# The second scan of a slab reads v from SBUF, and ScalarE's copy of v to PSUM stands one exponential later

### What does this kernel compute?

```python
xn = _layernorm(x, axis=-1)
# attn part: 1024 channels, 16 states each
delta = jax.nn.softplus(jnp.einsum('btd,ed->bte', xn, Wd) + bd)
a_pos = jax.nn.softplus(a_log) + 0.0001
def step(state, inp):
    x_t, delta_t = inp
    dt = delta_t[:, :, None]
    a_bar = jnp.exp(-dt * a_pos[None])
    state = a_bar * state + dt * b_param[None] * x_t[:, :, None]
    return (state, state.sum(-1))
y = scan(step)                       # over the tokens
attn = jnp.einsum('btd,ed->bte', y, Wo) + bo
# ffn part
real = xn @ cos(theta + theta_noise)
imag = xn @ sin(phi + phi_noise)
out = x + attn + jnp.sqrt(real * real + imag * imag)
```

### Which lines change?

The condition under which a scan reads v from SBUF goes from state 0 to states 0 and 1; the wait for the copy goes from state 1 to state 2; the copy stands ahead of exponential 4 and not of exponential 3, which puts it behind the eviction of the last slab's y (`y_out`, after exponential 3). Those that wait for the SBUF original to be free wait for one more scan. For the last slab only its first half unit is concerned.

```diff
@@ wait_v
-                e.wait_ge(scan, 16 * unit_of(s) + 1)
+                e.wait_ge(scan, 16 * unit_of(s) + 2)
@@ scan_state
-                if s in BY_POOL and n == 0 and u != 17:
+                if s in BY_POOL and n <= 1 and u != 17:
                     v = xn_slab(s, c0, c1)
-                elif s in BY_POOL and n == 1:
+                elif s in BY_POOL and n == 2:
                     e.wait_ge(vcp, BY_POOL.index(s) + 1)
@@ ScalarE, the loop over units and states
-                    if n == 3 and s in BY_POOL and u != 17:
+                    if n == 4 and s in BY_POOL and u != 17:
                         v_copy(s)
                     abar_exp(u, n)
```

### What does the profiler show before the change?

How to read it: one execution, slowest core, us unless ns; L and a number is a source line. 1 busy time by engine, 2 the same in 40 slices (tenths; PEclk the granted TensorE clock), 3 DMA queues, 4 the chain that set the end, 5 groups by cost and what they waited for, 6 DMA issues and landing times.

```text
span 659.4 us, 7712 instructions; the slowest of 8 cores (653.8 to 659.4 us)
## 1 busy us (share of the span) xinstructions
PE 440.6 (67%) x1784; PEld 178.4 (27%) x1784; DVE 620.6 (94%) x357; ACT 516.0 (78%) x586; POOL 374.1 (57%) x326
## 2 busy tenths in 40 slices
PE   2573554534566686655879666887696979596773
PEld 2451120100122222233323222332242324232321
DVE  4898999999999999999999796999999999999994
ACT  2776889889999999796777776987787887886870
POOL 2765969699766787975443635634253464532310
PEclk9977775665769787786998987999898999999967
DMA  7898046545383135593224231363535341136897
GB/s 230 215 230 260 0 114 190 141 129 159 70 218 96 48 90 167 133 211 77 60 83 110 95 96 65 95 122 71 96 65 96 64 97 64 64 80 96 128 207 207
DMA packets 36300, 79.81 MB, mean 121 GB/s; under 512 B 11424, under 2 KB 11680, under 8 KB 36256
## 3 DMA queue, kind: packets, MB, share of 16 engines
q1 hardware_dynamic: 28480, 56.11, 27.1%
q0 software_dynamic: 7488, 23.07, 22.4%
q10 hardware_dynamic: 288, 0.14, 0.1%
HBM read 68.82 MB, written 23.07 MB: 139 GB/s over the span
## 4 chain that ended last, share of the span: by engine, by line
DVE 29%; ACT 24%; issue 23%; PE 12%; DMA 5%; POOL 4%; DVEq 1%; ACTq 0%; SPq 0%; POOLq 0%
DVE grot L555 26%; ACT abar L696 13%; DMA xh<-xin 4%; PE yp L960 3%; PE F L919 3%; PE F L888 2%; ACT sq L731 2%; PE F L943 2%; PE F L934 2%; POOL sq L1145 1%; ACT cos_bf L722 1%; POOL xh L1150 1%; DMA sq<-xin 1%; ACT sq L736 1%; DVE bn L483 1%
## 5 line engine op out<-in xcount | busy, mean ns | idle before, releaser
L696 ACT ACTIVATE abar<-delta,nega 128x1024 f32<-128x1024 f32 (+1 forms) x288 | 292.2, 1044 | 48.3 <-DVE grot L555 47.1
L555 DVE TENSOR_TENSOR_SCAN grot<-abar,gcar,vps 128x1024 bf16<-128x1024 f32 (+1 forms) x153 | 294.0, 1994 | 13.1 <-ACT abar L696 11.3
L960 PE MATMUL yp<-grot,dgr 128*128 128x512 bf16 x512 | 183.8, 435 | 163.2 <-DVE grot L555 128.4
L555 DVE TENSOR_TENSOR_SCAN grot<-abar,win,vps 128x1024 bf16<-128x1024 f32 (+1 forms) x122 | 257.8, 2183 | 1.8 <-ACT vps L703 1.3
L960 PEld LDWEIGHTS yp<-grot,dgr 128*128 128x128 bf16 x512 | 44.5, 102 | 274.8 <-issue 252.4
L888 PE MATMUL F<-xnbf,wd_bf 128*128 128x512 bf16 x240 | 72.7, 432 | 6.8 <-ACT sq L731 5.3
L1139 POOL TENSOR_TENSOR xh<-xh,bot 128x512 f32<-128x512 f32 x32 | 42.6, 1330 | 49.0 <-DMA xh<-xin 48.9
L1125 POOL COPY gcar<-grot 128x2 bf16<-128x2 bf16 x80 | 25.5, 319 | 74.4 <-DVE grot L555 74.3
L1145 POOL TENSOR_TENSOR sq<-sq 128x512 f32<-128x512 f32 x32 | 43.8, 1370 | 38.2 <-ACT sq L731 38.2
L1150 POOL TENSOR_TENSOR xh<-xh,sq 128x512 f32<-128x512 f32 x32 | 40.6, 1269 | 42.5 <-ACT sq L738 42.4
L919 PE MATMUL F<-cos_bf,xnbf 128*128 128x512 bf16 x176 | 55.2, 445 | 11.0 <-ACT sq L731 8.8
(11 more groups left out here) (134 smaller groups left out, 583.0 us busy)
## 6 DMA issues: line engine op xcount, KB each, us to landing
dgr<-dgm POOLq DMA_DIRECT2D x16, 512.0 KB, 7.2
xh<-xin SPq DMA_DIRECT2D x32, 256.0 KB, 4.5
out<-xh SPq DMA_DIRECT2D x32, 256.0 KB, 2.5
out<-obuf POOLq DMA_DIRECT2D x16, 512.0 KB, 7.2
wo_st<-xin SPq DMA_DIRECT2D x8, 512.0 KB, 11.1
y_st<-xin SPq DMA_DIRECT2D x6, 512.0 KB, 5.7
obuf<-xin SPq DMA_DIRECT2D x5, 512.0 KB, 10.6
xn<-xkeep SPq DMA_DIRECT2D x10, 256.0 KB, 2.9
```

Of the source, the lines that this page charges most:

```text
L555: e.tensor_tensor_scan(out=grot[:, g + c0:g + c1], data0=abar[:, ab + c0:ab + c1], data1=v, initial=first, op0=ALU.mult, op1=ALU.add).then ...
L696: e.activation(out=abar[:, ab + c0:ab + c1], in_=delta[:, par + c0:par + c1], func=AF.Exp, scale=nega[:, dt * NST + n:dt * NST + n + 1]).t ...
L960: t = e.matmul(yp[:, a:a + 512], dgr[:, (s % 2) * 2048 + n * P:(s % 2) * 2048 + (n + 1) * P], grot[:, g + a:g + a + 512], start=(n == 0), ...
```

### What were the times without the change?

| | |
|---|---|
| time, median of 3 runs | 662.97 us (662.17 to 663.67) |
| the profiled execution's own time | 660.98 us |
| span of its slowest core | 659.4 us (eight cores: 653.8 to 659.4) |
| VectorE (DVE) busy | 620.6 us, 94% |
| ScalarE (ACT) busy | 516.0 us, 78% |
| TensorE (PE) busy | 440.6 us, 67% |
| GpSimd (POOL) busy | 374.1 us, 57% |
| VectorE idle ahead of scans, released by an exponential (L696) | 11.3 us, 6 times |
| VectorE idle ahead of scans, released by the copy of v (L703) | 2.5 us, 2 times |

### What happened to the run time?

Run time went up by 1.9%.

The changed kernel takes 675.86 us (median of 5, 674.85 to 678.38) against 662.97 us: a ratio of 1.0193, 95% interval 1.0173 to 1.0214. The forecast was 666.2 us, at most 670.5.

The account below looks back on a forecast made before the run. The prediction took VectorE to bound the kernel and summed 4 us of cost from second SBUF scans less 0.8 us of gain from the later copy, plus 3.2 us, to 666.2 us, range 662.8 to 670.5.

Parts of the forecast that it names:

- The bound: Whole kernel: VectorE bounds it, busy 94% of the span, nearly all in 276 state scans; no work goes away.
- The mechanism of the scans: SBUF scans of v: they and GpSimd operations shut each other out; 2.59 and 2.49 us against 2.323 us from PSUM.
- The size of it: Second SBUF scan in twelve full-length slabs: repeated chance collisions plus GpSimd getting in first cost 4 us in all.
- chance collisions: Second SBUF scans: they meet GpSimd as the first do, 6 x 0.27 + 6 x 0.17 = 2.6 us, perhaps less.
- a wait of 1.1 to 1.3 us: Between the two SBUF scans: a waiting GpSimd operation gets in and the second scan waits, in about three slabs.
- the worst case: GpSimd's 4.52 us operation at 158.80 gets ahead of a second scan, and a 2.35 us one likewise: near 671 us.
- The gain of the copy: ScalarE's copy of v, one exponential later: scan 2 starts about 0.4 us earlier at 160.13 and 573.69 us, gaining 0.8 us.
- The absorption: One of about three slabs where GpSimd gets in: the 1.1 to 1.3 us falls where VectorE waits for ScalarE anyway.
- The hoped-for other side: SBUF scans: VectorE always keeps its turn, only GpSimd is held up; 0.8 us gain kept, 662.0 us; no separate chance given.

### Why was the prediction wrong?

The main cause: with a second scan of each slab on SBUF, VectorE and GpSimd shut each other out. In seven of the twelve full slabs GpSimd got a turn between the two scans, and the SBUF scans took 13.3 us more than the same number of scans on PSUM, against 2.6 us before. With that part of the change alone, and the copy of v where it was, the kernel took 670.4 us, 7.8 us over the kernel before it. When the second SBUF scan was taken back in just those seven slabs, the cost was gone (660.45 us, against 660.72 us for the kernel before on that chip). The second cause is the place of the copy: it brought the rest, 670.4 to 675.9 us.

**The bound.** The prediction held that VectorE bounds the kernel. Right: it is busy 94% in both, and its longer scans and waits (14.6 us) make up nearly all of the 14.9 us between the spans. The state scans number 288, not the 276 that it gave; no term of its sum uses that.

**The mechanism of the scans.** The prediction held that a scan with both inputs in SBUF and a GpSimd operation exclude each other. Right: with GpSimd held back during these scans their excess fell from 13.3 to 1.2 us. The Trainium skill says so too, on the page "SBUF — State Buffer", section "Who interferes with whom": a VectorE instruction with two SBUF inputs contends with a GpSimd instruction that reads SBUF. By that, the trace agrees: a copy by GpSimd that takes 0.18 us elsewhere took 2.18 us beneath such a scan, and a scan behind GpSimd's 4.51 us multiplication ended 2.16 us after it.

**The size of it.** This step failed. The prediction put the second scans at 4 us: the chance collisions of the first scans over again, 2.6 us or less, and in about three slabs a wait of 1.1 to 1.3 us for a GpSimd operation that gets in first, one of them hidden. The SBUF scans' excess rose by 10.7 us, of which about 7.8 us reached the time. The chance collisions did not come again: in five slabs the second scan cost at most 0.1 us. What cost was GpSimd's turn between the scans, in seven slabs and not three, and at 0.6 to 4.4 us. The second scan isn't like the first. The first meets only what GpSimd happens to be doing; a GpSimd operation held up beneath it, or queued behind that one, can do its work before the second scan. The undisturbed pair of scans spans 4.56 us; the changed kernel's trace has pairs of 9.32, 6.18, 6.37, 5.53, 5.57, 5.54 and 5.86 us. The 4.5 us operation in the first of them (a multiplication; the prediction calls it an addition) had been seen and was put into the worst case; its pair of scans took 4.4 us more than the first scan before and one more at the usual pace.

**The gain of the copy.** This step failed by its sign. The prediction counted exponential 3 and the eviction of y ahead of the copy, 2.1 us, and expected 0.8 us of gain from the later deadline. It overlooked the jobs that ScalarE's loop has after exponential 3: the FFN's square, logarithm and exponential, the statistics, and evictions of the output. Going from "ahead of exponential 3" to "ahead of exponential 4" puts the copy behind whichever of these the slab has. VectorE's waits for it rose from 2.5 to 11.6 us. The largest, 5.64 us, came where the square ahead of the copy waited 4.27 us for a GpSimd addition; the next, 3.18 us in slab 14 where 1.23 us had been, came with no such job in between, behind a square that had waited 4.73 us and the 2.1 us that the prediction did count. With the copy placed behind the eviction but ahead of the jobs, its waits were 1.5 us and the time was 672.6 us. With GpSimd held back, the later copy still cost 6.1 us (678.0 against 671.9 us), so its place costs without the collisions too.

**The absorption.** The prediction counted that in one slab, where VectorE waits for ScalarE anyway, the second scan's extra time is hidden. It does not name the slab; slab 9, which has most of these waits, does not show it: the pair took 1.0 us more there, and VectorE's waits in that slab rose as well, from 6.8 to 8.9 us. With the copy back in its old place they were 8.8 us, all for exponentials, so there the wait for the copy had mostly changed name. A delay was absorbed one slab earlier: a wait of 3.8 us for an exponential in slab 8 fell to 1.6 us, and to nothing with the early copy, probably because VectorE came later to an exponential that was hardly later. So of the fall of the waits for exponentials, 11.3 to 6.1 us, the part in slab 8 is a true relief, and the part in slab 9 (6.8 to 3.3 us) is a change of name.

**The hoped-for other side.** The prediction's strongest rival was that VectorE always keeps its turn. It does not, but sometimes it does: in slab 4 it went ahead of a 2.35 us addition, which then took 4.45 us, and in slab 7 ahead of a cast of 1.04 us, which took 3.15 us; in slab 3 GpSimd's 4.51 us multiplication went first. What decides this was not tried.

### What carries over to other kernels?

Before moving an operand of VectorE from PSUM to SBUF, list what GpSimd has beside and just behind that instruction: two such VectorE instructions in a row can let a waiting GpSimd operation in between them, as here in seven slabs of twelve, and about its own length then goes onto VectorE. Where GpSimd had nothing to insert, or VectorE went first, the second SBUF scan was free; in the others it cost 0.6 to 4.4 us. And when an instruction is moved by one step in the loop that issues an engine's work, read everything that the loop issues between the two places, not just the operation named in the condition.

### What did the runs show that was not expected?

- Second SBUF scans cost far more than first ones: the first scans' excess was 2.6 us in twelve slabs, the second ones added 10.7 us, nearly all of it in seven of the twelve.
- Holding GpSimd off for the first two scans cleared the scans (excess 1.2 us), but VectorE's waits grew by 12.6 us and the kernel was no faster (671.9 against 670.4 us). GpSimd is busy only 57% of the span and still isn't free to wait: ScalarE's FFN work needs its additions in time, and VectorE needs ScalarE.
- GpSimd's issue of a store was not held up by an SBUF scan: at 507.96 us in the changed kernel it took 0.87 us, the median of its 16 issues, beside the pair of scans that started at 507.55 us.

```profile
507.96 0.87 POOL L1160 DMA_DIRECT2D out<-obuf  x1
...
507.55 4.85 DVE L555 TENSOR_TENSOR_SCAN grot<-abar,gcar,xn 128x1024 bf16<-128x1024 f32 x2
```
